# Token mixes by ScalarE and GpSimd, weight sums ahead of the scan, wider score products and earlier transposes in a two-layer vision kernel

### What does this kernel compute?

```python
# RWKV-7 layer: five mixes, their projections, a scan over the tokens
delta = shifted - hidden_states
xr = hidden_states + delta * x_r      # likewise xw, xk, xv, xa
r = xr @ W_r; k = xk @ W_k; v = xv @ W_v
def step(S, xs):
    r_t, w_t, k_t, v_t, a_t, b_t = xs
    sa = jnp.einsum('bhij,bhj->bhi', S, a_t)
    S = S * jnp.exp(w_t)[:, :, None, :] + sa[..., None] * b_t[:, :, None, :] + v_t[..., None] * k_t[:, :, None, :]
    o_t = jnp.einsum('bhij,bhj->bhi', S, r_t)
    return (S, o_t)
return o_flat * g @ W_o
# feed-forward: ternary weights need the mean of |w|
scale = 1.0 / jnp.clip(jnp.mean(jnp.abs(w)), 1e-05)
# attention: half of the 38 keys are kept
scores = jnp.einsum('bhqd,bhkd->bhqk', q, k) / jnp.sqrt(jnp.asarray(D, x.dtype))
topv = jax.lax.top_k(scores, k_keep)[0]
attn = jax.nn.softmax(masked, axis=-1)
```

### What was edited?

Four things are changed. For tiles 2 to 4, ScalarE scales delta by each mix vector and GpSimd adds the hidden state; VectorE keeps only delta. TensorE's first projection and second LoRA product move a step later (u = 3 and 4 in place of 2 and 3), and some GpSimd products are moved. The sums of |w1| are taken ahead of the scan, in place of steps 24 and 25. Each score product streams its 38 keys three times, so that it writes 114 columns, of which those behind the first 38 are overwritten by the next tile's or not read. The transposes of the scan's normalised output are issued one tile ahead of the product that reads them. A few semaphores are merged.

```diff
@@ TensorE, beside(t)
                 if j < 3:
-                    if u == 2:
+                    if u == 3:
                         project_lora(j + 2)
-                    elif u == 3:
+                    elif u == 4:
                         lora_out(j + 2)
-                    elif u == 4:
                         project_k(j + 2)
                     elif u == 5:
                         project_r(j + 2)
@@ TensorE, attn_out(j) split into turn_y(j) and attn_out(j)
-            for j in range(NT):
+            turn_y(0)
+            for j in range(NT):
+                if j + 1 < NT:
+                    turn_y(j + 1)
                 attn_out(j)
@@ TensorE, scores(n)
-                        ins = mm(ps(s, tile * T, (tile + 1) * T), qm[:, s, at:at + P],
-                                 kT[:, half * B * T + n * T:half * B * T + (n + 1) * T],
+                        keys = kT[:, half * B * T + n * T:half * B * T + (n + 1) * T]
+                        ins = mm(ps(s, tile * T, (tile + 3) * T), qm[:, s, at:at + P],
+                                 keys.unsqueeze(1).broadcast_to([P, 3, T]),
                                  start=(i == 0), stop=(i == len(parts) - 1))
@@ ScalarE
+            def scaled(j):
+                act.wait_ge(delta_ready, j - 1)
+                act.wait_ge(proj_mm, value_done(j - 2))
+                for m in MIXES:
+                    for k in range(KD):
+                        ins = fn(mix[:, j % 2, m, k], delta[:, k], ACT.Copy,
+                                 scale=pvec[:, MIX + 2 * m + k:MIX + 2 * m + k + 1])
+                    ins.then_inc(scaled_ready, 1)
...
             scan_awb(1)
+            scaled(2)
             embedded(4)
             for j in range(3):
+                if j:
+                    scaled(j + 2)
                 lora(j + 2)
                 gates(j + 2)
                 if j >= 1:
                     scan_copy(2 * j - 1)
@@ VectorE, beside(t)
                     if u == 0:
                         mix_delta(j + 2)
-                    if u < 5:
-                        mix_one(j + 2, MIXES[u])
...
-                if t in (24, 25):
-                    if t == 24:
-                        dve.wait_ge(l_tern, 48)
-                    ins = v.tensor_reduce(absum[:, t - 24:t - 23], w1t[:, t - 24:t - 23], X, ALU.add,
-                                          apply_absolute_value=True)
@@ VectorE, ahead of the scan
             ln_apply(0, 2)
+            dve.wait_ge(l_w1, 16)
+            abs_sums(0, w1t, 0, KD)
             keys_pack(1)
@@ GpSimd
+            def mix_add(j, i):
+                pool.wait_ge(scaled_ready, 5 * (j - 2) + i + 1)
+                m = mix[:, j % 2, MIXES[i]]
+                g.tensor_tensor(m, m, xnT[:, :, B + j * P:B + (j + 1) * P], ALU.add).then_inc(mix_ready, 1)
+
-            BESIDE = {4: (rk_first, 0), 6: (rk_second, 0), 12: (rk_first, 1), 14: (rk_second, 1),
-                      20: (rk_first, 2), 22: (rk_second, 2), 23: (rk_first, 3), 24: (rk_second, 3),
+            BESIDE = {6: (rk_first, 0), 7: (rk_second, 0), 14: (rk_first, 1), 15: (rk_second, 1),
+                      21: (rk_first, 2), 22: (rk_second, 2), 23: (rk_first, 3), 24: (rk_second, 3),
...
                 j, u = t // TPT, t % TPT
+                if j < 3 and u < 5:
+                    mix_add(j + 2, u)
```

More of the change, by code:

```diff
@@ L307, in build @@
         scan_first = sem("scan_first")
+        delta_ready, scaled_ready, l_w1 = sem("delta_ready"), sem("scaled_ready"), sem("l_w1")
         s_ready, scan_step, dec_ready, kv_ready, awb_ready, x_mm, sr_ready, o_mm, o_copied = [sem(n) for n in (
@@ L321, in build @@
             "q_mm", "q_ready", "v_mm", "v_ready", "v_out")]
-        v_blank, v_loaded = sem("v_blank"), sem("v_loaded")
+        v_loaded = sem("v_loaded")
         qm_zero, qm_ready, sc_mm, sc_ready, nb_ready, keep_ready, exp_ready, pm_ready, rinv_ready = [
@@ L329, in build @@
         zero_out = sem("zero_out")
-        lg_mm, oh_ready, score_in, score_ready, cnt_mm, slot_ready, ctl_ready = [sem(n) for n in (
-            "lg_mm", "oh_ready", "score_in", "score_ready", "cnt_mm", "slot_ready", "ctl_ready")]
+        lg_mm, oh_ready, score_in, score_ready, slot_ready, ctl_ready = [sem(n) for n in (
+            "lg_mm", "oh_ready", "score_in", "score_ready", "slot_ready", "ctl_ready")]
         xs_ready = sem("xs_ready")
@@ L426, in _ @@
             load_patches(sp, 4)
-            sp.dma_start(w1t[:], a["w1t"].rearrange("p (k n) -> p k n", k=KD)).then_inc(l_tern, 16)
+            sp.dma_start(w1t[:], a["w1t"].rearrange("p (k n) -> p k n", k=KD)).then_inc(l_w1, 16)
             sp.dma_start(w2t[:], a["w2t"].rearrange("p (k n) -> p k n", k=KH)).then_inc(l_tern, 16)
@@ L494, in _ @@
             sp.wait_ge(f2_mm, NT)
-            sp.dma_start(vS[0:GB * T], a["vblank"].rearrange("p (b h c) -> p b h c", b=GB, h=NH)).then_inc(v_blank, 16)
+            sp.dma_start(vS[0:GB * T], a["vblank"].rearrange("p (b h c) -> p b h c", b=GB, h=NH)).then_inc(v_loaded, 16)
             for e in range(EARLY, RING):
@@ L502, in _ @@
             v_img = v_dram[0:NTOK].rearrange("(t b) c -> b t c", b=B)
-            sp.wait_ge(v_blank, 16)
+            sp.wait_ge(v_loaded, 16)
             for g in range(NG):
@@ L651, in gate @@
                     pe.wait_ge(l_mid, 48)
+                    pe.wait_ge(l_tern, 32)
                 if j >= 2:
@@ L751, in _, with turn_y @@
             scan_out(9, 0, HD)
-            def attn_out(j):
+            def turn_y(j):
                 pe.wait_ge(y_ready, j + 1)
@@ L760, in attn_out @@
                 ins.then_inc(yT_mm, 1)
+            def attn_out(j):
                 pe.wait_ge(yT_ready, j + 1)
@@ L858, in values @@
                 pe.wait_ge(pt_ready, g + 1)
-                pe.wait_ge(v_loaded, 16 * (GB * g + 1))
+                pe.wait_ge(v_loaded, 16 * (GB * g + 2))
                 if g >= 1:
@@ L916, in _ @@
                         mm(dst, tri[:], oh[:, j], start=(j == 0), stop=True)
-                    layer(ps(3, NT * NE, (NT + 1) * NE), lambda k: ones[:], lambda k: oh[:, k], NT).then_inc(cnt_mm, 1)
+                    layer(ps(3, NT * NE, (NT + 1) * NE), lambda k: ones[:], lambda k: oh[:, k], NT).then_inc(lg_mm, 1)
                 for u in range(2):
@@ L1360, in mix_delta @@
                 dve.wait_ge(xT_ready, j + 1)
-                if j >= 1:
+                if j >= 3:
+                    dve.wait_ge(scaled_ready, 5 * (j - 2))
+                elif j >= 1:
                     dve.wait_ge(mix_ready, 5 * j)
-                step(v.tensor_tensor(delta, xnT[:, :, j * P:(j + 1) * P], xnT[:, :, B + j * P:B + (j + 1) * P],
-                                     ALU.subtract))
+                ins = v.tensor_tensor(delta, xnT[:, :, j * P:(j + 1) * P], xnT[:, :, B + j * P:B + (j + 1) * P],
+                                      ALU.subtract)
+                if j >= 2:
+                    ins.then_inc(delta_ready, 1)
+                else:
+                    step(ins)
             def mix_one(j, m):
-                if j >= 2:
-                    dve.wait_ge(proj_mm, lora_done(j - 2) if m in (1, 4) else key_done(j - 2) if m == 2
-                                else value_done(j - 2))
                 for k in range(KD):
@@ L1433, in beside @@
                     keys_norm(j + 1)
-                if t in (24, 25):
-                    if t == 24:
-                        dve.wait_ge(l_tern, 48)
-                    ins = v.tensor_reduce(absum[:, t - 24:t - 23], w1t[:, t - 24:t - 23], X, ALU.add,
-                                          apply_absolute_value=True)
-                    if t == 25:
-                        ins.then_inc(abs_sum, 1)
                 if t == 27:
@@ L1562, in _ @@
             ln_apply(1, 4)
+            dve.wait_ge(l_tern, 32)
             abs_sums(1, w2t, KD, KH)
@@ L1707, in _ @@
             shared_act(0)
-            dve.wait_ge(cnt_mm, 1)
+            dve.wait_ge(lg_mm, NT + 1)
             dve.wait_ge(oh_ready, 1)
```

### Where does the old version spend its time?

The page is one execution under the profiler, slowest core; times in us unless marked ns, Lnnn a source line. Parts: engine busy times, 40 slices in busy tenths (PEclk is TensorE's granted clock), DMA queues, the critical chain, the costliest instruction groups (busy, mean ns, idle before and its releaser), DMA issues. The chain is left out here.

```text
span 534.4 us, 7323 instructions
## 1 busy us (share of the span) xinstructions
PE 464.3 (87%) x2348; PEld 334.5 (63%) x2348; DVE 328.2 (61%) x1178; ACT 133.5 (25%) x356; POOL 177.9 (33%) x206
## 2 busy tenths in 40 slices
PE   3989979989789985899979889995898999999995
PEld 2654545556354563454856778884555678989884
DVE  1569999999999999572571599997241411010102
ACT  1440322313112132453014333332104112121220
POOL 0355766667676673100222243441010200000003
PEclk9999999999999997699988755555556899999999
DMA  8954503021050016600049101100000023999003
GB/s 304 388 105 163 172 1 118 2 89 50 0 144 0 1 27 249 232 2 0 1 127 366 59 9 11 11 10 9 2 0 1 29 64 111 307 316 319 25 20 102
DMA packets 44209, 52.69 MB, mean 99 GB/s; under 512 B 19175, under 2 KB 37201, under 8 KB 43180
## 3 DMA queue, kind: packets, MB, share of 16 engines
q1 hardware_dynamic: 41228, 48.53, 28.5%
q10 hardware_dynamic: 2464, 2.39, 1.4%
q0 software_dynamic: 480, 1.31, 0.8%
HBM read 44.42 MB, written 9.90 MB: 102 GB/s over the span
## 5 line engine op out<-in xcount | busy, mean ns | idle before, releaser
L543 PE MATMUL psum<-r 128*128 128x80 f32 (+2 forms) x432 | 69.7, 319 | 0.7 <-ACT r L1167 0.7
L1859 POOL TENSOR_TENSOR sr<-r 128x512 f32<-128x512 f32 x38 | 48.8, 1283 | 53.1 <-DVE r L1474 53.1
L543 PEld LDWEIGHTS psum<-r 128*128 128x128 f32 (+1 forms) x432 | 57.0, 182 | 7.9 <-ACT r L1167 1.1
L670 PE MATMUL psum<-r,ident 128*128 128x512 f32 x76 | 42.6, 643 | 16.2 <-DVE r L1461 16.1
L1749 DVE TENSOR_TENSOR r<-r,psum 128x320 f32<-128x320 f32 x16 | 7.8, 488 | 76.8 <-ACT r L1265 76.8
L683 PEld LDWEIGHTS psum<-sr,ident 128*128 128x128 f32 x320 | 40.1, 191 | 8.5 <-issue 7.0
L666 PE MATMUL psum<-r,ident 128*128 128x512 f32 x76 | 43.2, 651 | 1.3 <-POOL r L1845 1.2
L841 PE MATMUL psum<-r 128*128 128x38 f32 x192 | 39.9, 385 | 3.7 <-POOL r L1898 2.9
L683 PE MATMUL psum<-sr,ident 128*128 128x128 f32 (+1 forms) x320 | 42.4, 278 | 0.7 <-POOL sr L1859 0.7
L841 PEld LDWEIGHTS psum<-r 128*128 128x128 f32 x192 | 37.9, 299 | 6.3 <-POOL r L1898 4.9
L1845 POOL TENSOR_TENSOR r<-r 128x512 f32<-128x512 f32 x38 | 40.3, 1062 | 0.3 <-DMA r<-r 0.3
(11 more groups left out here) (247 smaller groups left out, 844.5 us busy)
## 6 DMA issues: line engine op xcount, KB each, us to landing
r<-in_gate_up SPq DMA_DIRECT2D x8, 1024.0 KB, 6.2
r<-in_down SPq DMA_DIRECT2D x12, 512.0 KB, 8.7
packed_dram<-r SPq DMA_DIRECT2D x4, 768.0 KB, 3.2
r<-packed_dram SPq DMA_DIRECT2D x3, 768.0 KB, 4.9
xs_dram<-in_zero SPq DMA_DIRECT2D x16, 128.0 KB, 3.1
w1t<-in_gate_up SPq DMA_DIRECT2D x2, 1024.0 KB, 7.1
sr<-in_down SPq DMA_DIRECT2D x4, 512.0 KB, 9.3
w2t<-in_gate_up SPq DMA_DIRECT2D x2, 1024.0 KB, 8.7
```

Of the source, the lines that this page charges most:

```text
L543: ins = mm(dst, lhs(k), rhs(k), start=(k == 0), stop=(k == chunks - 1))
L670: mm(ps(x_bank(t), 0, ST), ident[:], decayed[t % 2], start=False, stop=True).then_inc(x_mm, 1)
L1859: g.tensor_tensor(dst, s4(state[t % 2]), along_i(tcol(t, PR)), ALU.mult).then_inc(sr_ready, 1)
```

### What were the times without the change?

| what | value |
|---|---|
| time, median of 3 (lowest to highest) | 537.97 us (535.58 to 538.01) |
| the profiled execution: its time, its span | 536.27 us, 534.4 us |
| scan, about 37 to 200 us: 60 to 110 us | VectorE busy 48.68 of 50, TensorE 44.09, GpSimd 33.02, ScalarE 13.57 |
| 210 to 306 us | attention of layer 0 ends, feed-forward, queries and keys |
| 306 to 372 us | scores, top-k, softmax, values |
| 380 to 396 us | output projection of the attention |
| 433 to 520 us | experts, on TensorE |

### What was expected?

VectorE was taken to bound the first 24 scan steps and attention. 10 us gained on VectorE less 5 us taken back by TensorE left about 5, plus 0.5 for transposes: 532 us, range 524 to 537.

### What happened to the run time?

The edit saved 1.7% of the run time.

The changed kernel takes 528.0 us (median of 4, 527.44 to 528.57) against 537.05 us (median of 4, 535.58 to 538.01): a ratio of 0.9834, 95% interval 0.9806 to 0.9863. It is faster by 9 us. The profiled executions took 528.57 and 536.27 us, with spans of 526.7 and 534.4 us.

What follows compares the result with a forecast made beforehand.

Steps and rivals of the forecast that it cites:

- VectorE bounds the scan, and sums of |w1| are free ahead of it: 2 us: Scan steps 24 and 25: summing |w1| costs about 2 us; ahead of the scan it fits VectorE's 3.49 us GpSimd wait.
- 15 mixes at 0.55 us are 8 us of gain ahead of what TensorE takes back: First 24 scan steps, bound by VectorE: without mixes it saves 15 x 0.55, about 8 us.
- TensorE stands still for ScalarE's copy, behind the gates, about 1.8 us for each of tiles 3 and 4; 5 us taken back in all: Scan, step u = 4: TensorE waits about 1.8 us each for tiles 3 and 4; 5 us taken back in all.
- Wider score products change nothing unless the clock lasts into the output projection: Attention: VectorE busy 49.09 of 52 us, so no gain; a full clock in the output projection would save 8 us more.
- Earlier transposes: 0.5 us: Transposes of the scan's normalised output, issued one tile earlier: 0.5 us of gain.
- TensorE may become the limit of attention with 114 columns: Attention at the low clock: adds 5 us while scan stalls eat the remaining gain, giving 541 us; chance of slower 0.06.

### Why was the prediction right in its direction and range, and where it missed?

The forecast was 532 us in 524 to 537; 528.0 was measured, a gain of 9 us where 6 was forecast. The gain has three terms, and each was undone alone in the changed kernel. With the sums of |w1| back in the scan it took 531.8 us, with the mixes back on VectorE and the old order of TensorE 530.3 us, and with keys streamed once 528.9 and 530.7 us in two runs. That is 3.8, 2.3 and 0.9 to 2.7 us, rough figures, as executions of one kernel differ by 1 to 5 us. The traces are sharper. The main cause is VectorE's work in the scan: the mixes and sums gone from it shorten the steps by 3.6 us (91.65 to 90.31 us from the update of the state in step 0 to that in step 23, 9.92 to 7.67 us for the next two steps). Next to it, and nearly as large, stands TensorE's clock in the value projection, worth 3.2 us.

That the time fell inside the range is in part luck. The mixes were to give 3 us net (8 less 5) and gave 1.3 us in that stretch and some 0.5 us ahead of it; the clock's 3.2 us were not in the sum at all.

- *VectorE bounds the scan, and sums of |w1| are free ahead of it: 2 us.* Right. The sum took 2.28 us in a wait of 3.49 us, of which 1.30 us were left, and the two steps that held it became 2.25 us shorter; with the sum put back into them they took 9.91 us again.
- *15 mixes at 0.55 us are 8 us of gain ahead of what TensorE takes back.* Too large. Take the changed kernel with TensorE's projections at their old steps, where TensorE doesn't wait for ScalarE's copy of the scan's outputs. From update 0 to update 23, a stretch that holds 14 of the 15 mixes, it took 86.63 us in place of 91.65: 5.0 us, where 14 mixes at 0.55 us are 7.7. VectorE's busy time fell by 6.6 us only (89.33 to 82.69 us), and its idle time grew by 1.6 us. Part of both is seen. The operation that forms delta took 0.78 us at 68.91 us of the changed kernel, beside a GpSimd operation, and 0.42 us in the same step of the kernel before, at 71.95 us; that step fell by 0.28 us only, from 4.29 to 4.01. And some steps now wait for TensorE: with the projections at their old steps, those that end at updates 3 and 19 took 4.86 and 3.94 us (4.54 and 3.75 in the kernel before), with VectorE waiting 0.79 and 0.61 us for the product with the decayed state. In the second, TensorE had itself waited 0.76 us for a mix from GpSimd.
- *TensorE stands still for ScalarE's copy, behind the gates, about 1.8 us for each of tiles 3 and 4; 5 us taken back in all.* Right in mechanism; the size was too large. TensorE waited for the copy 1.34 us in each, and with the copy put ahead of the gates each of the two steps was 1.57 us shorter, update 0 to update 23 took 87.75 us in place of 90.31, and the kernel 524.9 us. With the projections at their old steps that stretch took 86.63 us, 1.1 us less again, of which 0.6 us is one VectorE operation that took 0.77 us in place of 0.17, which no edit explains. In all the new order cost 3.7 us (90.31 less 86.63), not 5.
- *Wider score products change nothing unless the clock lasts into the output projection.* This is the step that failed. Attention and the output projection were read rightly: the pace there stayed VectorE's, and the clock in the output projection 0.50. But the value projection stands behind the scores of the first two images, and the selection of the second waits for a copy that stands behind it on ScalarE. Before, the clock was 0.60 there, and its 20 products took 7.26 us; now it was 1.00, and they took 4.71 us, and from the first selection to the second it took 6.29 us in place of 9.48. Putting the wide products alone into the kernel before took 3.5 us off (533.1 against 536.6 us) and gave the same 4.71 us. The kernel before shows a clock of 0.66 from 290 to 300 us, and this was not costed.
- *Earlier transposes: 0.5 us.* Not seen. From update 37, the last, to the first selection it took 98.84 and 98.04 us in two traces without them and 97.04 to 98.59 us in seven with them; they were not undone alone.
- *TensorE may become the limit of attention with 114 columns.* It didn't. At the low clock TensorE was busy 42.85 of 52 us with 38 columns; with 114 it was busy 21.74 of 30 us, because the clock rose to 0.73. The 192 score products took 33.0 us of TensorE's busy time against 39.9 us, three times the columns in less time.

The Trainium skill, page "TensorE: Matmul & The Clock Gate", section "Part 1: The HAM clock gate (the "warmup" mystery)", says that "the default state is throttled, and activity releases the throttle". The value projection agrees: at 0.60 behind narrow products, and at 1.00 behind wide ones. The output projection doesn't: TensorE was busy 15.82 of 16 us in it, and the clock was 0.50. The page "SBUF — State Buffer" of the Trainium skill, section "SBUF: two separate sides", says that VectorE and GpSimd share a pair of ports, and that of a VectorE instruction with two inputs in SBUF and a GpSimd instruction that reads SBUF, the one that starts first holds the pair for its whole length. Delta has two such inputs; its 0.78 us beside a GpSimd product that had begun 0.24 us earlier, against 0.42, agrees in direction. No run here isolates it.

### What carries over to other kernels?

Cost a change stage by stage, also in stages where its engine isn't the limit on average: the clock that a burst of short products leaves behind is paid by the next dense stretch, and if the chain runs through that stretch, wider useless products can pay for themselves. When an operation is moved to a later step of a fixed in-order program, follow what stands behind its result on the other engines: here a copy behind the gates held TensorE up, and moving that one line ahead gave a kernel of 524.9 us in place of 528.0. Taking work off the engine that sets the pace gives the sum of its durations only while no other engine then sets the pace, and while the work that stays keeps its durations: here 7.7 us of mixes became 6.6 us of busy time and 5.0 us of the scan.

### What did the runs show of the hardware?

- TensorE stayed at the low clock while busy nearly all the time: in the output projection of the changed kernel it was busy 15.82 of 16 us at 0.50, with products of 256 columns, of which a third had weights of one row. Its clock next rose in the shared expert, whose products of 512 columns began at 398.09 us (0.65 from 400.0 to 405.6 us, 1.00 behind that). This goes against what one would take alone from the sentence of the Trainium skill quoted above, that activity releases the throttle; the measurement decides. The windows of the changed kernel:

```profile
372.00:388.00 16.00, 15.82 (x31) 8.43 (x31) 5.71 (x19) 1.61 (x3) 2.52 (x4) 0.50 0.00 0
...
400.00:405.60 5.60, 5.60 (x18) 3.21 (x17) 0.17 (x1) 3.71 (x7) 0.00 (x0) 0.65 0.01 3
405.60:410.00 4.40, 4.40 (x40) 4.40 (x40) 0.89 (x2) 0.00 (x0) 0.00 (x0) 1.00 0.01 2
```

- A VectorE operation of 16 columns in the step that ends at update 22 took 0.17 us in three traces of kernels with the mixes on GpSimd, and 0.77 us in three others, with no edit that explains it. In each a GpSimd multiplication began within 0.03 us of it. So a difference of 0.6 us in one step between two traces can be chance.
- Where the clock was high, 12 score products took 1.49 us with 114 columns and 1.43 us with 38; at 0.50, 12 with 38 columns took 2.78 us. The page's groups of the changed kernel and of the one before (line, engine, operation, shapes, count, busy us, mean ns, idle before):

```profile
L848 PE MATMUL psum<-r 128*128 128x114 f32 x192 | 33.0, 338 | 12.2 <-POOL r L1921 11.5
```

```profile
L841 PE MATMUL psum<-r 128*128 128x38 f32 x192 | 39.9, 385 | 3.7 <-POOL r L1898 2.9
```
